# A state-space layer and a 34-expert feed-forward on one core: a new order in the first turn, and eight second layers of batch 2 in three products

### What is the reference?

```python
# x (4,256,256), ctx (4,256,128); DI=256 channels, 16 states, conv of 4 taps
u = silu(conv(in_proj_w @ ctx) + conv_b)
dt_lo, Bm, Cm = split(x_proj_w @ u)                 # 8, 16, 16 rows
delta = softplus(dt_proj_w @ dt_lo + dt_proj_b)
state = state * exp(delta * A) + (delta * u) * Bm   # along the 256 tokens
y = (sum_n state * Cm + D * u) * silu(layernorm(x))
x = x + y
f = layernorm(x)
gates = top-6 softmax of (f @ router_w + router_b), renormalised
out = x + mean_shared(expert(f)) + sum_e gates[e] * expert_e(f)   # expert: relu(f@w1+b1)@w2+b2, hidden 176
```

### What was edited?

In the head, batch 1's `u` is made before the split of batch 0's norm, and its projection (`xall`) and the copy of its result (`dtl`) are made there and not at pairs 3 and 1; its `dt` product moves ahead of the second layer. In the first turn the scan's 16 units begin at pair 2 and not 3, two pairs hold two units (10 and 13) where three did (7, 11, 14), and a decay whose buffer is freed by a unit of the pair before stands in its unit's own pair. Batch 2's convolution begins at pair 16 and not 15; batch 1's norm, scores and gates move as well. In batch 2's turn, pairs 16 to 23 get second layers in three products, and the norm and scores for batch 3 stand one pair earlier.

```diff
--- before.py
+++ after.py
@@ -77,24 +77,35 @@
 NEXT = [("xin", 14), ("cv0", 15), (("taps", 1, KC), 16), ("econv", 17), ("uclip", 17), ("usig", 18), ("u", 19), ("xall", 20),
         ("dtl", 21), ("dt", 21), ("sp", 22), ("over", 22), ("delta", 23)]
 TURN = [(n, at, 1) for n, at in UNITS + ZGATE + BACK] + [(n, at, 2) for n, at in NEXT]
+BACK2 = [("yfold", 15), ("x1", 16), ("x1s", 16), ("mean", 18), ("centre", 18), ("sq", 18), ("sqs", 18), ("var", 19), ("r2", 19), ("norm", 19),
+         ("xh", 20), ("xl", 20), ("logits", 21), ("top", 21), ("ex", 21), ("gates", 21), ("turn", 22), ("gates_out", 22)]
+TURN2 = [(n, at, 1) for n, at in UNITS + ZGATE + BACK2]
 BEHIND = ("var", "logits", "xall", "dt", "turn", "spread")
-AHEAD = [("xall", 1), ("turn", 0), ("logits", 1)]
-
-
-UNIT_AT = [3, 4, 5, 6, 7, 7, 8, 9, 10, 11, 11, 12, 13, 14, 14, 15]
+AHEAD = [("dt", 1), ("turn", 0), ("var", 1), ("logits", 1), ("logits", 3)]
+LATE = [("mean", 3)]
+
+
+UNIT_AT = [2, 3, 4, 5, 6, 7, 8, 9, 10, 10, 11, 12, 13, 13, 14, 15]
+
+
+def decay_at(u):
+    p = UNIT_AT[u]
+    return p if p == 2 or UNIT_AT[u - 2] == p - 1 else p - 1
+
+
 TURN0 = [(("bu", 0, 0), 2, 1), (("bu", 0, 1), 2, 1)]
 for _c in range(NC):
     for _k in range(KD):
         _u = 2 * _c + _k
-        TURN0 += [(("decay", _c, _k), max(UNIT_AT[_u] - 1, 3), 1), (("scan", _c, _k), UNIT_AT[_u], 1), (("prod", _c, _k), UNIT_AT[_u], 1)]
+        TURN0 += [(("decay", _c, _k), decay_at(_u), 1), (("scan", _c, _k), UNIT_AT[_u], 1), (("prod", _c, _k), UNIT_AT[_u], 1)]
         TURN0 += [(("bu", (_u + 2) // 2, _k), UNIT_AT[_u], 1)] if _c + 1 < NC else []
         TURN0 += [(("fold", _c, _k), UNIT_AT[_u], 1)]
 TURN0 += [("stats", 4, 1), ("rs1", 5, 1), ("nb1", 6, 1), ("zz", 7, 1), ("ez1", 8, 1), ("ez2", 9, 1), ("ez3", 10, 1), ("zmul", 12, 1),
-          ("xin", 15, 2), ("cv0", 15, 2), ("yfold", 15, 1), (("taps", 1, 2), 16, 2), ("x1", 16, 1), ("x1s", 16, 1),
-          (("taps", 2, 3), 17, 2), (("taps", 3, KC), 17, 2), ("econv", 17, 2), ("uclip", 18, 2), ("usig", 18, 2), ("u", 19, 2),
-          ("mean", 20, 1), ("centre", 20, 1), ("sq", 20, 1), ("sqs", 20, 1), ("var", 21, 1), ("xall", 21, 2), ("dtl", 22, 2), ("dt", 22, 2),
-          ("r2", 21, 1), ("norm", 21, 1), ("xh", 22, 1), ("xl", 22, 1), ("logits", 23, 1), ("top", 23, 1), ("ex", 23, 1), ("gates", 23, 1),
-          ("sp", 23, 2), ("over", 23, 2), ("delta", 23, 2), ("turn", NP, 1), ("gates_out", NP, 1)]
+          ("xin", 16, 2), ("cv0", 16, 2), ("yfold", 15, 1), (("taps", 1, 2), 16, 2), ("x1", 17, 1), ("x1s", 17, 1),
+          (("taps", 2, 3), 18, 2), (("taps", 3, KC), 18, 2), ("econv", 18, 2), ("uclip", 19, 2), ("usig", 19, 2),
+          ("mean", 20, 1), ("centre", 20, 1), ("sq", 20, 1), ("sqs", 20, 1), ("u", 21, 2), ("var", 21, 1), ("xall", 21, 2),
+          ("r2", 21, 1), ("norm", 21, 1), ("xh", 22, 1), ("logits", 22, 1), ("xl", 22, 1), ("dtl", 22, 2), ("top", 22, 1),
+          ("ex", 22, 1), ("gates", 22, 1), ("dt", 22, 2), ("sp", 23, 2), ("over", 23, 2), ("delta", 23, 2), ("turn", 23, 1), ("gates_out", 23, 1)]
 
 
 HEAD = [(("warm", None, 11), 0), ("xin", 0), (("warm", None, 16), 0), ("cv0", 0), (("taps", 1, KC), 0), (("warm", "conv_done", 6), 0), ("econv", 0), ("uclip", 0),
@@ -117,16 +128,16 @@
          (("taps", 1, 2), 1), (("warm", None, 22), 0), ("w1h", 0), ("x1", 0), ("mean", 0), (("warm", None, 13), 0), (("taps", 2, 3), 1),
          ("centre", 0), ("sq", 0), ("xch", 0), ("w1l", 0), (("taps", 3, KC), 1), ("xcl", 0), ("var", 0), (("warm", None, 4), 0),
          (("l1", 0), 0), (("l1", 1), 0), (("l1", 2), 0), ("econv", 1), ("w1h", 0), ("w1l", 0),
-         ("uclip", 1), ("r2", 0), ("norm", 0), (("zr", 0), 0), ("usig", 1), ("xh", 0), ("logits", 0), ("xl", 0), ("u", 1),
-         ("top", 0), (("zr", 1), 0)]
+         ("uclip", 1), ("r2", 0), ("norm", 0), ("usig", 1), ("u", 1), ("xh", 0), ("logits", 0), ("xall", 1), ("xl", 0), ("dtl", 1),
+         (("zr", 0), 0), ("top", 0), (("zr", 1), 0)]
 OPEN = [[("ex", 0), ("gates", 0), (("zr", 2), 0)],
-        [("dtl", 1)],
-        [("gt0", 0), ("sp", 1), ("over", 1), ("delta", 1)],
-        [("xall", 1), ("dt", 1), ("spread", 0)],
+        [("sp", 1), ("over", 1), ("delta", 1)],
+        [("gt0", 0)],
+        [("dt", 1), ("spread", 0)],
         [("turn", 0), ("gates_out", 0)]]
 
 
-SPLIT = []
+SPLIT = {2: range(16, NP), B - 1: range(NP)}
 BIG = 2.0 ** 63
 
 
@@ -317,7 +328,7 @@
             def beside(b, p):
                 due = list(OPEN[p]) if first(b) and p < len(OPEN) else []
                 for i in range(B - 1):
-                    due += [(n, i + d) for n, at, d in (TURN if i else TURN0) if i * NP + at == b * NP + p and i + d < B]
+                    due += [(n, i + d) for n, at, d in {0: TURN0, 2: TURN2}.get(i, TURN) if i * NP + at == b * NP + p and i + d < B]
                 return due
 
             for name, b in HEAD:
@@ -336,11 +347,11 @@
 
         def split(b, p):
 
-            return p in SPLIT or (type(b) is int and b == B - 1)
+            return p in SPLIT.get(b, ())
 
         def nth_split(b, p):
 
-            return b * len(SPLIT) + sum(split(b, q) for q in range(p + 1))
+            return sum(split(f, q) for f in range(b + 1) for q in range(NP) if (f, q) <= (b, p))
 
         def final_batch(b):
             return type(b) is int and b == B - 1
@@ -348,6 +359,9 @@
         def total(b, k):
 
             return dA[0][:, 0, :] if k and final_batch(b) else acc[:, k, :]
+
+        def behind(name, b):
+            return (name in BEHIND or (name, b) in LATE) and (name, b) not in AHEAD
 
         def first(b):
             return type(b) is int and b == 0
@@ -661,12 +675,12 @@
                         wait_hg(pe, *before(b, p, ZB))
                     first_layer(p, xh[:, b % 2], xl[:, b % 2])
                 for name, at in beside:
-                    if name not in BEHIND or (name, at) in AHEAD:
+                    if not behind(name, at):
                         step(name, at)
                 if exists(b, p, SKEW):
                     second_layer(*before(b, p, SKEW))
                 for name, at in beside:
-                    if name in BEHIND and (name, at) not in AHEAD:
+                    if behind(name, at):
                         step(name, at)
 
             def first_layer(p, high, low):
@@ -752,6 +766,8 @@
                         if first(b):
                             act.wait_ge(aneg_done, 1)
                             act.wait_ge(const_done, 3)
+                    if (b, c, k) == (1, 0, 1):
+                        act.wait_ge(ld_g[0], 32)
                     act.activation(dA[k][:, :, 0:1], zeros, ACT.Copy)
                     for j in range(2):
                         n = k * NS + 2 * c + j
```

### What does the profiler show before the change?

The page is one execution under the profiler, slowest core; times in us unless marked ns, Lnnn a source line. Parts: engine busy times, 40 slices in busy tenths (PEclk is TensorE's granted clock), DMA queues, the critical chain, the costliest instruction groups (busy, mean ns, idle before and its releaser), DMA issues.

```text
span 388.7 us, 6569 instructions
## 1 busy us (share of the span) xinstructions
PE 357.6 (92%) x2306; PEld 325.3 (84%) x2306; DVE 262.1 (67%) x448; ACT 223.3 (57%) x560; POOL 197.5 (51%) x159
## 2 busy tenths in 40 slices
PE   6439789999869979999999999999999998999997
PEld 4228668799758968989999889999999898999996
DVE  3588787687877845769997457699864615544444
ACT  2689875573754153738754446477523345667672
POOL 0389868065977400259994102589851023454542
PEclk9859899999996999999999999999999999999999
DMA  7496941276731222399623224886222234233320
GB/s 227 163 308 195 334 121 42 75 242 171 250 111 29 81 81 50 111 297 288 181 72 86 79 59 142 284 286 173 81 83 82 65 103 150 81 100 92 90 74 27
DMA packets 30686, 54.07 MB, mean 139 GB/s; under 512 B 3290, under 2 KB 8638, under 8 KB 30654
## 3 DMA queue, kind: packets, MB, share of 16 engines
q1 hardware_dynamic: 30654, 53.67, 45.6%
HBM read 52.34 MB, written 1.31 MB: 138 GB/s over the span
## 4 chain that ended last, share of the span: by engine, by line
PE 62%; DVE 12%; issue 8%; ACT 7%; POOL 6%; DMA 4%; SPq 0%; DVEq 0%; POOLq 0%; ACTq 0%
PE acc L645 24%; PE z L678 8%; PE z L680 8%; PE z L679 8%; PE dA L645 4%; POOL bu L1109 4%; DVE dA L935 3%; DMA bt<-bc 2%; PE z L531 2%; POOL ya L1125 1%; DMA bc<-xd 1%; PE z L551 1%; ACT dA L758 1%; DVE cv L892 1%; DVE hg L1049 1%
## 5 line engine op out<-in xcount | busy, mean ns | idle before, releaser
L645 PE MATMUL acc<-hg,w 128*128 128x256 f32 x564 | 135.6, 383 | 2.5 <-DVE hg L1049 1.7
L678 PE MATMUL z<-xh,w1l 128*128 128x256 f32 x376 | 118.2, 314 | 0.3 <-DVE xl L1010 0.3
L645 PEld LDWEIGHTS acc<-hg,w 128*128 128x128 f32 x564 | 103.3, 192 | 15.2 <-DVE hg L1049 2.1
L1109 POOL TENSOR_TENSOR bu<-bt,du 128x512 f32<-128x512 f32 x64 | 81.0, 1278 | 58.5 <-DVE du L929 43.9
L848 ACT ACTIVATE z<-z,par 128x256 f32<-128x256 f32 x176 | 70.5, 439 | 68.5 <-PE z L680 66.8
L1049 DVE TENSOR_TENSOR hg<-z,gt 128x512 f32<-128x512 f32 x88 | 60.4, 686 | 71.9 <-ACT z L848 68.6
L680 PE MATMUL z<-xh,w1h 128*128 128x256 f32 x376 | 105.7, 281 | 0.0
L679 PE MATMUL z<-xl,w1h 128*128 128x256 f32 x376 | 105.6, 281 | 0.0
L935 DVE TENSOR_TENSOR_SCAN dA<-dA,bu 128x512 f32<-128x512 f32 x60 | 73.4, 1223 | 11.3 <-POOL bu L1109 7.5
L678 PEld LDWEIGHTS z<-xh,w1l 128*128 128x128 f32 x376 | 71.1, 189 | 3.5 <-issue 1.5
L679 PEld LDWEIGHTS z<-xl,w1h 128*128 128x128 f32 x376 | 71.2, 189 | 1.6
(11 more groups left out here) (165 smaller groups left out, 443.0 us busy)
## 6 DMA issues: line engine op xcount, KB each, us to landing
w<-in_w SPq DMA_DIRECT2D x92, 256.0 KB, 2.8
ct<-bc SPq DMA_DIRECT2D x32, 256.0 KB, 5.5
bt<-bc SPq DMA_DIRECT2D x31, 256.0 KB, 4.8
stage<-in_w SPq DMA_DIRECT2D x11, 512.0 KB, 6.4
gt<-gates SPq DMA_DIRECT2D x14, 128.0 KB
xr<-in_xr SPq DMA_DIRECT2D x4, 256.0 KB, 5.9
x<-in_xT SPq DMA_DIRECT2D x4, 256.0 KB, 5.0
out<-x SPq DMA_DIRECT2D x3, 256.0 KB, 6.6
```

Of the source, the lines that this page charges most:

```text
L645: mm = pe.matmul(total(b, k), weights, h, start=t + n == 0 and (k == 0 or final_batch(b)), stop=last, skip_group_check=True)
L678: pe.matmul(z[p % ZB][:, i, :], w1l[:, t, one], high[:, k, :], start=k == 0, stop=False)
L1109: pool.tensor_tensor(bu[:, r, :].rearrange("p (j l) -> p j l", j=2), bt[:, c % BRING], du[:, k:k + 1, :].broadcast_to([P, 2, L]), ALU.mult ...
```

### How long did it take before?

| what | value |
|---|---|
| time, median of 3 runs | 390.08 us (387.55 to 390.62) |
| the profiled execution's own time | 390.49 us |
| its span in the profile | 388.7 us |
| PE (TensorE matmul) busy | 357.6 us, 92% |
| DVE (VectorE) busy | 262.1 us, 67% |
| ACT (ScalarE) busy | 223.3 us, 57% |
| POOL (GpSimd) busy | 197.5 us, 51% |
| chain that ended last | PE 62%, DVE 12%, issue 8%, ACT 7%, POOL 6%, DMA 4% |

### What was predicted before the run?

It took the first turn as bound by the chain through VectorE and its feeds, which starves TensorE, and the end of batch 2 by TensorE itself. Sum: 390 - 4 (first turn) - 2 (batch 2) = 384 us, range 379.5 to 389 us.

### Faster or slower?

Run time went down by 2.7%.

The changed kernel took 378.50 us (median of 4 runs, 378.26 to 378.54). The kernel before, timed beside it, took 388.87 us (387.55 to 390.62). The ratio is 0.9729 with a 95% interval of 0.968 to 0.9779: faster, and by 10.4 us where 6 were forecast. One run told of further on, at 385.93 us, was a slow one, and its ratio leaves it out.

The account below looks back on a forecast made before the run.

Parts of the forecast that it names:

- 10.4 us of TensorE's waits and of clock: First turn: waits of 3.8, 2.5 and 1.7 us plus 2.4 us of lower clock, the most that could be gained.
- expected 4 of them: First turn: 4 us gained of the 10.4 us at most.
- The start of the scan: First turn: the earlier projection in the head brings the load of broadcast B rows, ending at 80.6 us, forward 1 to 2 us.
- The order: First turn: the scan has one pair more and one doubled pair fewer, VectorE's work unchanged; no separate size given.
- The later place of batch 2's projection: First turn: standing one pair (3.15 us) later covers most of the 3.8 us wait and so the fall of the clock.
- The feared wait at pair 2: First turn: unit 0 now stands before the gate product of pair 3, which may cost TensorE about 1 us.
- its slow case: First turn: VectorE, blocked in pair 2 by unit 0's scan, delays gate products; about 394 us; chance 0.08 of over 1% slower.
- the saving: Batch 2: second layers in twelve split products save 0.31 us in each of eight pairs, 2.5 us together.
- the deduction: Batch 2: splits fall on engines about half idle, so only 0.5 us is taken off for a wait.
- The base: Whole kernel: the starting time of 390 us from which the gains were subtracted.

Follow-up runs that it names:

- One run told of further on: The slowest run of the changed kernel with four decays put one pair ahead of their units again: 385.93 us, where that kernel's median was 380.58 us.
- the new opening alone: Kernel before with only batch 1's u, projection and its copy in the head, dt ahead of the second layer, delta ahead of the gates' copy: 386.14 us.
- the new order alone: Kernel before with only the first turn's new table (units from pair 2, two doubled pairs, decays, convolution, norm and scores moved), old opening: 383.68 us.

### Why the prediction had the direction and missed the size

**The main cause.** In the first turn VectorE's program, and not TensorE's, set the pace, and the change makes the z gate product come 8.1 us sooner behind batch 0's scores (41.1 us and not 49.2). About half is an earlier start: with the new opening alone it came 3.8 us sooner. The other half is the order within the turn: with that alone it came 4.2 us sooner, and 2.8 us were lost again when four decays were put back one pair ahead in the changed kernel. TensorE, which had waited for gate products and for the z gate and had then run for ten microseconds at a granted clock of 0.58 and 0.74, no longer does either, and the turn is 8.8 us shorter (93.5 us and not 102.35). With the part in batch 2 undone the kernel took 379.7 us, so the turn is nearly the whole gain. Each half alone leaves TensorE a wait: with the opening alone the turn was 2.3 us shorter, with the order alone 5.0, and with both 8.8.

**The place and the direction were right.** The prediction said that the first turn was starved and that the chain there ran through VectorE and what feeds it. It counted 10.4 us of TensorE's waits and of clock as what could be had, and expected 4 of them. The turn gave 8.8. That is the mis-sized term and the step that failed. It has two parts, the start of the scan and the order.

**The start of the scan was read from the wrong row.** The prediction gave the opening 1 to 2 us, because the chain of waits showed a load of the broadcast B rows that ended at 80.6 us. But several such loads stand in a row, and this was a later one: the first was issued at 73.33 us and landed 3.7 us later, at 77.0. GpSimd's first product (79.70 us) was released by VectorE's `du`, which ended at 78.93 + 0.69 = 79.6 us, and from there GpSimd ran five products without a gap, past the end of the named load. `du` had waited for delta, and this for the `dt` matmul behind a second layer and for ScalarE, which copied the gates first. The change takes away both, and the scan starts 3.9 us sooner. The rows did come 2.0 us sooner behind the scores (first issue at 6.0 us before, 4.0 after), as forecast. That was needed, as in the changed kernel the first rows land at 72.7 us and `du` ends at 73.2, but it didn't set the start.

**The order was given no price.** The prediction said that VectorE's work was unchanged and named one doubled pair fewer, but put no time to it. The work is the same; what went were VectorE's waits. It had waited 4.7 us, three times, for ScalarE's relu, as ScalarE stood at a decay whose buffer VectorE itself had still to free, with the relu of the next pair behind it in its program. The longest of the three, in the kernel before (VectorE's waits between 81 and 117 us, then rows of VectorE and of ScalarE; L848 is the relu, L755 and L758 the decay):

```profile
DVE hg L1049 <- ACT z L848: 4.7, 3, 2.3
```

```profile
106.41 0.69 DVE L948 TENSOR_TENSOR pr<-dA,ct 128x512 f32<-128x512 f32 x1
109.38 0.69 DVE L1049 TENSOR_TENSOR hg<-z,gt 128x512 f32<-128x512 f32 x1 [2.28 <-ACT z L848]
```

```profile
107.14 0.17 ACT L755 ACTIVATE dA<-zeros 128x2 f32<-128x2 f32 x1 [1.59 <-DVE pr L948]
107.25 0.85 ACT L758 ACTIVATE dA<-delta,aneg 128x255 f32<-128x255 f32 x2
...
108.56 0.79 ACT L848 ACTIVATE z<-z,par 128x256 f32<-128x256 f32 x2
```

With the new order alone this wait was gone, and with four decays put back ahead in the changed kernel 2.6 us of it returned and the kernel took 380.6 us and not 378.5.

**The later place of batch 2's projection did not do what was said.** It was to cover most of the 3.8 us wait. With the projection back at pair 15 in the changed kernel nothing was lost: 378.6 us. The z gate ends at 41.1 + 0.7 = 41.8 us behind the scores, and TensorE comes to the end of pair 15's first layer at about 43 us. With the opening alone, the z gate ended at 46.1 us, and TensorE still waited 2.8 us at the same place; so the opening without the new order gained only 2.3 us. With the new order alone, where the projection stands one pair later, the place may have spared about 0.6 us.

**The feared wait at pair 2 is real, but the opening removes it.** The scan of unit 0 now stands ahead of one more gate product; the prediction took off about 1 us for it, and its slow case rested on it. With the new order and the old opening TensorE did wait 1.0 us for a gate product there. In the changed kernel, where the scan starts sooner, it waits for no gate product in the turn.

**What is left in the turn.** One wait of 2.4 us for the halved squares, and behind it a granted clock of 0.66 for five microseconds. In the six other kernels, which had all or part of the new turn, it was between 1.8 and 3.3 us. Waits and clock together went from about 9.1 + 2.4 us (all waits of TensorE in the turn, the two below a microsecond too) to 2.4 us and 4.17 x (1 - 0.66) = 1.4 us, which is 7.7 of the 8.8 us; the remaining 1.1 us I can't put down to a row.

**In batch 2 the saving was sized well and the deduction too small.** A split pair takes 1.41 us and an f32 pair 1.73, so eight save 2.6 us, as forecast. The prediction took off 0.5 us for waits. TensorE waited 1.5 us for batch 3's gates at pair 22 and 1.4 us (1.1 before) for the sum of batch 2's output, and 1.2 us were left. The engines were taken as about half idle there, but where batch 3's router steps run VectorE was busy for 6.86 us of 10 before (302 to 312 us) and for 9.54 of 10 in the changed kernel (290 to 300 us), with its splits of the gate products ahead of the router's steps; with the transpose of the gates one pair later the first wait vanished and batch 2's turn fell from 73.75 to 71.9 us. This part of the change was left about 1.8 us short by one table entry.

**The base was 390 us**, where the comparison beside the changed kernel had 388.9. From 390 us the two measured parts give 390 - 8.8 - 1.2 = 380.0 us, inside the range of 379.5 to 389 us. That the time fell 1.0 us below it is in part luck with the head: all four runs of the changed kernel lie between 378.26 and 378.54 us, and its trace has the short head; with the long one, 67.71 - 64.78 = 2.9 us more, it would take about 381 us (an estimate). The 8.8 us in place of 4 are not luck.

### What carries over to other kernels?

Where the engine at the limit waits for a slower helper, add up what lengthens the helper's own chain, waits for third engines included, and not only its work: here 4.7 us of VectorE's waits for ScalarE were visible before the change. In a program that an engine runs in order, a step whose buffer comes free late is best placed behind the work that others need; one pair earlier looks like a head start and can be a block (2.4 us of the turn here, for four decays). And when a chain of waits names a load, look whether it was the first of its kind: the last input to arrive is found at the consumer, by comparing when each of its inputs was ready.

### What did the runs show of the hardware?

VectorE's split of a gate product takes 0.68 us for 128x512, but up to 1.70 us when GpSimd's split of w2 begins first. From the changed kernel, VectorE's timeline:

```profile
293.25 1.69 DVE L1080 TENSOR_TENSOR hl<-hg,hh 128x512 fp32r<-128x512 f32 x1
...
301.28 0.68 DVE L1080 TENSOR_TENSOR hl<-hg,hh 128x512 fp32r<-128x512 f32 x1
```

and GpSimd's:

```profile
293.10 1.28 POOL L1161 TENSOR_TENSOR w2l<-w,w2h 128x512 fp32r<-128x512 f32 x1 [1.52 <-ACT w2h L871]
...
301.78 1.32 POOL L1161 TENSOR_TENSOR w2l<-w,w2h 128x512 fp32r<-128x512 f32 x1 [2.48 <-ACT w2h L871]
```

The first pair overlaps, GpSimd ahead, and VectorE's ends 1.0 us late, 0.56 us after GpSimd's; in the second VectorE is ahead and loses nothing. Both operations read two tensors in SBUF. The Trainium skill, page "SBUF — State Buffer", section "Who interferes with whom", says that a VectorE instruction with two SBUF inputs contends with a GpSimd instruction that reads SBUF, that the lock on the ports they share is exclusive, and that issue order decides who blocks. The rows of the first pair agree. The slowed split at 293 us stands directly ahead of the router's steps for which TensorE then waited 1.5 us, so part of that wait may come from it. The half-size split directly ahead of the sum of batch 2's output, for which TensorE waited 1.4 us, overlaps a GpSimd split in the same way, and took 1.29 us:

```profile
309.31 1.29 POOL L1161 TENSOR_TENSOR w2l<-w,w2h 128x512 fp32r<-128x512 f32 x1 [2.26 <-ACT w2h L871]
```

```profile
309.59 1.29 DVE L1080 TENSOR_TENSOR hl<-hg,hh 128x256 fp32r<-128x256 f32 x1
310.91 0.69 DVE L1085 TENSOR_TENSOR x<-acc,x 128x512 f32<-128x512 f32 x1
```

No run here parted the overlap from the place of the splits.

The length of the head is not a constant of the kernel. With the same program ahead of the scores, these came at 64.78 us in one trace and at 67.71 in another, with a granted clock of 1.00 and 0.68 between 45 and 50 us.
